# A state-space scan whose second half's output products move from VectorE to GpSimd, with products in place and more buffers

## The edit

Each state now takes its two halves in different ways. Half 0 keeps its output product on VectorE; half 1 has it on GpSimd, except for the last state. Both read C from a copy in SBUF (csb) that ScalarE makes, and write the product in place of the states. Decays and inputs have three buffers instead of two, and states four. The extra buffers lie where the raw feed-forward weights were, so VectorE waits for their quantization before it writes there. The softmax's normalization becomes a tensor_tensor with a broadcast operand, and the order of TensorE's work in a state is changed to match. The hunk with the names of the semaphores is left out.

```diff
--- before.py
+++ after.py
@@ -113,6 +113,11 @@
         w2_raw = part(area, 2048, 2048)
         xin = part(area, 4096, NH * B * (L + TAPS - 1)).rearrange("p (h b l) -> p h b l", h=NH, b=B)
         w1q, w2q = (b.bitcast(BF16) for b in bsb)
+        spare = [part(area, 1024 * i, 1024) for i in range(4)]
+        decays = [lb[0], lb[1], spare[0]]
+        dbus = [lb[2], lb[3], spare[1]]
+        states = [lb[4], lb[5], spare[2], spare[3]]
+        csb = [lb[6], lb[7]]
 
         cw = small[:, 0:8].rearrange("p (h k) -> p h k", h=NH)
         cb, dtb, dsk = small[:, 8:10], small[:, 10:12], small[:, 12:14]
...
@@ -324,12 +329,26 @@
             pool.wait_ge(s["du_first"], 1)
             pool.wait_ge(s["du_ready"], 1)
 
-            for m in range(STEPS):
+            def input_term(m):
                 n, h = m // NH, m % NH
                 pool.wait_ge(s["b_copied"], n + 1)
-                if m >= 2:
-                    pool.wait_ge(s["scan"], m - 1)
-                pool.tensor_tensor(lb[2 + h], bsb[n % 2], du[:, h, :], ALU.mult).then_inc(s["dbu"], 1)
+                if m >= 3:
+                    pool.wait_ge(s["scan"], m - 2)
+                pool.tensor_tensor(dbus[m % 3], bsb[n % 2], du[:, h, :], ALU.mult).then_inc(s["dbu"], 1)
+
+            def output_term(n):
+
+                pool.wait_ge(s["scan"], NH * n + 2)
+                pool.wait_ge(s["c_copied"], n + 1)
+                hs = states[(NH * n + 1) % 4]
+                pool.tensor_tensor(hs, csb[n % 2], hs, ALU.mult).then_inc(s["hc1"], 1)
+
+            for m in range(NH):
+                input_term(m)
+            for n in range(DS - 1):
+                for h in range(NH):
+                    input_term(NH * (n + 1) + h)
+                output_term(n)
 
             st.add(pool.iota(iota, [[1, P]], base=0, channel_multiplier=0, allow_small_or_imprecise_dtypes=True))
             st.add(pool.iota(t8[0], [[P, NT]], base=0, channel_multiplier=1, allow_small_or_imprecise_dtypes=True))
@@ -449,8 +468,9 @@
                 v.wait_ge(s["lnp"], c + 1)
                 v.tensor_tensor(halves(delta, c), halves(delta, c), lb[2 + c].rearrange("p (h t) -> p h t", h=NH), ALU.add).then_inc(s["delta_ready"], 1)
 
-            for i in range(2):
-                st.add(v.memset(lb[i].rearrange("p (b l) -> p b l", b=B)[:, :, 0:1], 0.0))
+            v.wait_ge(s["wquant"], 2)
+            for d in decays:
+                st.add(v.memset(d.rearrange("p (b l) -> p b l", b=B)[:, :, 0:1], 0.0))
             st.wait()
             v.sem_inc(s["sequence_starts"], 1)
@@ -459,7 +479,7 @@
 
             def finish_y(h, cols):
 
-                v.wait_ge(s["ysum"], STEPS - 1 + h)
+                v.wait_ge(s[f"ysum{h}"], DS)
                 v.wait_ge(s["z_ready"], NT)
                 st.link(v.scalar_tensor_tensor(out=u[:, h, cols], in0=u[:, h, cols], scalar=dsk[:, h:h + 1], in1=bank(4 + 2 * h, 2)[:, cols], op0=ALU.mult, op1=ALU.add))
                 v.tensor_tensor(du[:, h, cols], u[:, h, cols], z[:, h, cols], ALU.mult).then_inc(s["y_ready"], 1)
@@ -469,18 +489,19 @@
                 n, h = m // NH, m % NH
                 v.wait_ge(s["dbu"], m + 1)
                 v.wait_ge(s["dA"], m + 1)
-                v.tensor_tensor_scan(lb[4 + h], lb[h], lb[2 + h], 0.0, ALU.mult, ALU.add).then_inc(s["scan"], 1)
-
-                v.wait_ge(s["scan"], m + 1)
-                v.wait_ge(s["cmat"], n + 1)
-                if m >= 2:
-                    v.wait_ge(s["ysum"], m - 1)
-                v.tensor_tensor(lb[6 + h], bank(2, 2), lb[4 + h], ALU.mult).then_inc(s["hc"], 1)
+                if n >= 2:
+                    v.wait_ge(s[f"ysum{h}"], n - 1)
+                v.tensor_tensor_scan(states[m % 4], decays[m % 3], dbus[m % 3], 0.0, ALU.mult, ALU.add).then_inc(s["scan"], 1)
+
+                if h == 0 or n == DS - 1:
+                    v.wait_ge(s["scan"], m + 1)
+                    v.wait_ge(s["c_copied"], n + 1)
+                    v.tensor_tensor(states[m % 4], csb[n % 2], states[m % 4], ALU.mult).then_inc(s["hc0" if h == 0 else "hc_last"], 1)
 
                 if h == 0 and 1 <= n <= NT:
                     v.wait_ge(s["att_exp"], n)
                     st.link(v.reciprocal(arec[:, n - 1:n], asum[:, n - 1:n]))
-                    v.tensor_scalar(ex[:, (n - 1) % 2, :], ex[:, (n - 1) % 2, :], arec[:, n - 1:n], None, ALU.mult).then_inc(s["att_norm"], 1)
+                    v.tensor_tensor(ex[:, (n - 1) % 2, :], ex[:, (n - 1) % 2, :], arec[:, n - 1:n].broadcast_to([P, L]), ALU.mult).then_inc(s["att_norm"], 1)
                 if h == 1 and n < NT:
                     v.wait_ge(s["energy"], n + 1)
                     v.tensor_reduce(nmax[:, n:n + 1], ps[:, 0, 0:L], AX, ALU.max, negate=True).then_inc(s["att_max"], 1)
@@ -798,9 +819,9 @@
 
             def decay(m):
                 n, h = m // NH, m % NH
-                if m >= 2:
-                    act.wait_ge(s["scan"], m - 1)
-                act.activation(lb[h].rearrange("p (b l) -> p b l", b=B)[:, :, 1:L],
+                if m >= 3:
+                    act.wait_ge(s["scan"], m - 2)
+                act.activation(decays[m % 3].rearrange("p (b l) -> p b l", b=B)[:, :, 1:L],
                                delta[:, h, :].rearrange("p (b l) -> p b l", b=B)[:, :, 1:L],
                                ACT.Exp, scale=Aneg[:, h, n:n + 1]).then_inc(s["dA"], 1)
@@ -810,14 +831,24 @@
                     act.wait_ge(s["dbu"], NH * (n - 1))
                 act.copy(bsb[n % 2], bank(0, 2)).then_inc(s["b_copied"], 1)
 
+            def copy_c(n):
+                act.wait_ge(s["cmat"], n + 1)
+                if n >= 2:
+                    act.wait_ge(s["hc0"], n - 1)
+                    act.wait_ge(s["hc1"], n - 1)
+                act.copy(csb[n % 2], bank(2, 2)).then_inc(s["c_copied"], 1)
+
             copy_b(0)
+            copy_c(0)
             act.wait_ge(s["delta_ready"], 2)
             act.wait_ge(s["sequence_starts"], 1)
             decay(0)
             for n in range(DS):
+                if n + 1 < DS:
+                    copy_b(n + 1)
                 decay(NH * n + 1)
                 if n + 1 < DS:
-                    copy_b(n + 1)
+                    copy_c(n + 1)
                     decay(NH * n + 2)
                 if 1 <= n <= NT:
                     t = n - 1
@@ -1003,36 +1034,44 @@
             spread_b(1)
 
             pe.wait_ge(s["relu"], 2 * NH)
-            for m in range(STEPS):
-                n, h = m // NH, m % NH
-                pe.wait_ge(s["hc"], m + 1)
-                if h == 1 and n + 1 < DS:
+
+            def add_up(n, h):
+                for c in range(2):
+                    ins = pe.matmul(bank(4 + 2 * h + c), ident[:], states[(NH * n + h) % 4][:, c * 512:(c + 1) * 512], start=n == 0, stop=n == DS - 1)
+                ins.then_inc(s[f"ysum{h}"], 1)
+
+            for n in range(DS):
+                if n + 1 < DS:
+                    pe.wait_ge(s["c_copied"], n + 1)
                     spread(2, DS + n + 1, s["cmat"])
-                if h == 1 and NT <= n < DS - 2:
-                    if n == NT:
-                        pe.wait_ge(s["attT"], NT)
-                    spread_b(n + 2)
-                for c in range(2):
-                    ins = pe.matmul(bank(4 + 2 * h + c), ident[:], lb[6 + h][:, c * 512:(c + 1) * 512], start=n == 0, stop=n == DS - 1)
-                ins.then_inc(s["ysum"], 1)
-
-                if h == 0 and n < NT:
+                pe.wait_ge(s["hc0"], n + 1)
+                add_up(n, 0)
+
+                if n < NT:
                     pe.wait_ge(s["b_copied"], n + 2)
                     pe.matmul(ps[:, 0, 0:L], qT[:, n * P:(n + 1) * P], kT[:, (n // LT) * L:(n // LT + 1) * L], start=True, stop=True
                               ).then_inc(s["energy"], 1)
-                if h == 0 and 1 <= n <= NT:
+                if n >= 1:
+                    pe.wait_ge(s["hc1"], n)
+                    add_up(n - 1, 1)
+                if 1 <= n <= NT:
                     t = n - 1
                     pe.wait_ge(s["att_norm"], t + 1)
                     pe.wait_ge(s["b_copied"], n + 2)
                     for k in range(LT):
                         ins = pe.transpose(ps[:, 1, k * P:(k + 1) * P], ex[:, t % 2, k * P:(k + 1) * P], ident[:])
                     ins.then_inc(s["attT_ps"], 1)
-                if h == 1 and n < NT:
+                if n < NT:
 
                     pe.wait_ge(s["att_exp"], n + 1)
                     if n >= 1:
                         pe.wait_ge(s["attT"], n)
                     spread_b(n + 2)
+                elif n < DS - 2:
+                    pe.wait_ge(s["attT"], NT)
+                    spread_b(n + 2)
+            pe.wait_ge(s["hc_last"], 1)
+            add_up(DS - 1, 1)
 
             for t in range(NT):
                 pe.wait_ge(s["y_ready"], 2 + t // (NT // 2))
```

(2 more changed lines are left out.)

## The program it belongs to

```python
delta = softplus(dt_proj(dt_lo) + dt_proj_b)
A = -exp(A_log)
def step(state, xs):
    d_t, B_t, C_t, u_t = xs
    dA = exp(d_t[..., None] * A)
    state = state * dA + (d_t * u_t)[..., None] * B_t[:, None, :]
    y_t = einsum('ben,bn->be', state, C_t)
    return (state, y_t)
y = scan(step)                      # over the 256 positions
y = (y + D * u) * silu(z)
```

## The kernel as it stood

| what | us |
|---|---|
| median of 3 runs | 655.9 |
| lowest and highest run | 653.26, 658.07 |
| span of the profiled execution | 651.5 |
| VectorE busy in it | 453.6 (70%) |
| GpSimd busy in it | 317.8 (49%) |
| ScalarE busy in it | 234.0 (36%) |
| TensorE busy in it | 409.1 (63%) |

### One profiled run, no edit

One profiled execution on the slowest core, in us unless ns is written; L12 is line 12 of the kernel. 1 busy time (PEld: TensorE's weight loads), 2 busy tenths in 40 slices (PEclk: granted clock), 3 DMA queues, 4 the chain that ended last, 5 costly groups with the idle time before them and its releaser, 6 DMA issues.

```text
span 651.5 us, 8495 instructions
## 1 busy us (share of the span) xinstructions
PE 409.1 (63%) x1867; PEld 272.1 (42%) x1868; DVE 453.6 (70%) x1008; ACT 234.0 (36%) x463; POOL 317.8 (49%) x271
## 2 busy tenths in 40 slices
PE   6454767666667255686048999999998989300000
PEld 3121222222222123465037888888886768200000
DVE  4988999999999979886972555555553425863424
ACT  3695334434332177532533344434342333000000
POOL 4506463645454044200727776666664540377774
PEclk9785888877877858695557999999998988755555
DMA  8970000000000040479105666666689995333342
GB/s 258 317 215 1 1 0 0 1 0 1 1 0 0 24 105 1 98 150 306 44 0 133 190 195 176 175 166 173 169 126 127 147 117 117 96 112 115 112 121 81
DMA packets 57866, 67.93 MB, mean 104 GB/s; under 512 B 6587, under 2 KB 51315, under 8 KB 57843
## 3 DMA queue, kind: packets, MB, share of 16 engines
q1 hardware_dynamic: 48306, 42.46, 21.9%
q0 software_dynamic: 9536, 25.20, 20.6%
HBM read 48.77 MB, written 18.87 MB: 104 GB/s over the span
## 4 chain that ended last, share of the span: by engine, by line
PE 36%; DVE 28%; POOL 12%; DMA 11%; issue 7%; ACT 4%; SPq 1%; POOLq 0%; DVEq 0%; PEldq 0%
PE ps L1189 10%; DVE big L472 10%; POOL w L365 9%; DMA y_dram<-area 8%; PE ps L1209 8%; PE ps L1016 4%; PE ps L1178 4%; DVE big L478 3%; POOL big L332 2%; PE ps L991 2%; DVE area L688 2%; PE ps L1202 2%; DMA wgate<-in_L_ffn_w_gate_dram 1%; DVE big L405 1%; PE ps L1107 1%
## 5 line engine op out<-in xcount | busy, mean ns | idle before, releaser
L359 POOL DMA_INDIRECT area<-xln_dram,g x128 | 121.4, 948 | 79.5 <-PE ps L1178 61.9
L332 POOL TENSOR_TENSOR big<-w,big 128x1024 f32<-128x1024 f32 x32 | 78.2, 2447 | 73.4 <-DVE big L472 51.6
L1189 PE MATMUL ps<-w,area 128*128 x512 | 109.0, 337 | 0.0
L472 DVE TENSOR_TENSOR_SCAN big<-big 128x1024 f32<-128x1024 f32 x32 | 101.0, 3155 | 3.7 <-POOL big L332 3.7
L1016 PE MATMUL ps<-big,ident 128*128 128x512 f32 x128 | 82.7, 782 | 30.0 <-DVE big L478 30.0
L703 DVE TENSOR_TENSOR area<-ps,area 128x96 f32<-128x96 f32 x128 | 32.8, 256 | 84.1 <-ACT area L914 84.0
L1209 PE MATMUL ps<-big,area 96*128 x256 | 86.6, 421 | 0.0
L365 POOL DMA_INDIRECT w<-y_dram,g x64 | 61.8, 966 | 46.9 <-DMA y_dram<-area 27.7
L1189 PEld LDWEIGHTS ps<-w,area 128*128 128x128 f32 x512 | 83.7, 197 | 0.6 <-issue 0.3
L908 ACT COPY area<-ps 128x256 f32<-128x256 f32 x128 | 47.7, 373 | 98.7 <-PE ps L1178 98.7
L715 DVE COPY area<-ps 128x256 f32<-128x256 f32 x128 | 53.6, 419 | 31.4 <-DMA y_dram<-area 30.1
(11 more groups left out here) (221 smaller groups left out, 601.6 us busy)
## 6 DMA issues: line engine op xcount, KB each, us to landing
y_dram<-area SPq DMA_DIRECT2D x128, 128.0 KB
w<-in_L_ffn_w_dram SPq DMA_DIRECT2D x16, 768.0 KB, 9.5
big<-in_L_ffn_w_dram SPq DMA_DIRECT2D x4, 1536.0 KB, 10.4
area<-in_L_ffn_w_dram SPq DMA_DIRECT2D x2, 1024.0 KB, 10.3
area<-xln_dram,g POOLq DMA_INDIRECT x128, 3.7
xt<-in_x_dram SPq DMA_DIRECT2D x1, 1024.0 KB, 6.0
xln_dram<-area SPq DMA_DIRECT2D x1, 1024.0 KB, 6.6
w<-y_dram,g POOLq DMA_INDIRECT x64, 2.8
```

Of the source, the lines that this page charges most:

```text
L332: pool.tensor_tensor(lb[2 + h], bsb[n % 2], du[:, h, :], ALU.mult).then_inc(s["dbu"], 1)
L359: pool.indirect_dma_start(g_buf[i % GATHERS], None, xln_dram, bass.IndirectOffsetOnAxis(ap=idx[:, i:i + 1], axis=0)).then_inc(gathered[i % ...
L472: v.tensor_tensor_scan(lb[4 + h], lb[h], lb[2 + h], 0.0, ALU.mult, ALU.add).then_inc(s["scan"], 1)
L1189: ins = pe.matmul(ps[:, 2 + n % 2, 0:I2], gT_buf[n % 2][:, k * P:(k + 1) * P], w13[:, bass.ds(e * (KH * I2) + k * I2, I2)], start=k == 0, ...
```

## Expected

The prediction took the scan stage to be bound by VectorE and GpSimd excluding each other on a shared resource: 655.9 + 35 + 21 - 3 = 709 us, 8 in 10 between 692 and 720.

## On the chip

Run time went up by 6.0%.

The changed kernel takes 694.4 us (median of 4 runs, 689.26 to 695.47) against 655.8 us before (also 4 runs): ratio 1.0597, 95% interval 1.0541 to 1.0653, slower by 38.6 us. The forecast was 709 with a range from 692 to 720. The span of the profiled execution is 692.0 us against 651.5.

The account below looks back on a forecast made before the run.

Parts of the forecast that it names:

- scan and GpSimd product exclude each other: Scan stage, second half: the two never run together, so the 4.65 us period is their sum, 2.35 + 2.28.
- a VectorE product with two SBUF operands joins them: Scan stage: seventeen output products left on VectorE, now reading only SBUF, are excluded too; 17 x 1.22 = 21 us become serial.
- one scan that waited for GpSimd: Scan issued at 152.36 during GpSimd's product (to 153.69) took 3.48 us, against 2.28 with GpSimd idle.
- one product ahead of the scan stage: VectorE product issued at 51.20 took 3.10 us, waiting for GpSimd's product that ended at 53.21.
- both engines side by side: Scan-stage rival: exclusion covers only part of such instructions, 16 x 7.05 instead of 16 x 9.3, about 620 us; faster: 0.03.
- only the scan excluded: Scan-stage rival: the scan excludes but the SBUF product does not, about 688 us; no chance of its own given.
- ScalarE's copies and TensorE's sums: Scan stage: the copies, about 1 us each, and the sums fit in the period.
- the length of a turn: Scan stage: excluded work for two steps grows from 9.3 to 3 x 2.35 + 2 x 2.28 + 1.22 = 12.8 us.
- 35 + 21: Scan stage: fifteen output products moved to GpSimd add 35 us; seventeen on VectorE, read from SBUF, add 21 us.
- those were not what ended last: Scan stage: the third and fourth buffers remove waits for buffers, but these waits did not set the end.
- only 3 us were given back: Scan stage, half with the attention work: 3 us subtracted for gaps there.

## Looking back

### Why the prediction was right in direction and too high in size

**The main cause.** The change put more work onto a resource that VectorE and GpSimd hold in turns: fifteen output products of the scan on GpSimd, and seventeen on VectorE that now read both operands from SBUF. The scan stage took 191.4 instead of 153.6 us. It handles sixteen states in two halves each; in a state after the attention work (a late state) every scan, GpSimd product and VectorE product ends 2.14 to 2.21 or 1.08 us after the one before it on the other engine, 11.86 us for six of them, against 9.30 for a state with four. With VectorE's seventeen products read from PSUM again, and TensorE's next C put behind them, the kernel took 677.5 instead of 694.4 us. With GpSimd's fifteen products on half their columns, the other half left without the factor C, it gained 16.3 us. By those runs the seventeen cost 16.9 us, and the fifteen, at twice the gain of half of them, some 33 us if the other half costs the same. The sum of about 50 is more than the 38.6 measured. What is left, about 11 us, was given back by the new buffers and order together, if these costs add; it is a difference, and no run measured it by itself.

The Trainium skill, "SBUF — State Buffer", section "Who interferes with whom", says that a VectorE instruction with two SBUF inputs contends with a GpSimd instruction that reads SBUF, that one with at most one SBUF input, outside the 2-port perf modes, does not, and that the shared port pair behind this is an exclusive lock. This case agrees: 1.23 us beside GpSimd with C in PSUM, a record of 3.18 with C in SBUF.

**Right: scan and GpSimd product exclude each other, and a VectorE product with two SBUF operands joins them.** The forecast took this from one scan that waited for GpSimd and from one product ahead of the scan stage. The rivals that it named, both engines side by side (620 us) and only the scan excluded (688 us), did not come: 694.4 us lies nearer to the second than to the forecast, but VectorE's product from SBUF did wait, and where it read PSUM again, so that of VectorE's work on the states only the scan was excluded, the kernel took 677.5 us. ScalarE's copies and TensorE's sums fitted in the late half, as forecast: VectorE and GpSimd were busy there for 59.2 and 59.4 of 59.4 us.

**Too high: the length of a turn.** The forecast summed 3 x 2.35 + 2 x 2.28 + 1.22 = 12.83 us for a state, by the records of instructions that nobody held up, where the same lengths gave 9.26 before: 3.57 us more. In a dense sequence of turns the same instructions end 2.14 to 2.21 and 1.08 us apart: 11.86 us measured, 2.56 more than before. For the added products that makes 15 x 2.14 + 17 x 1.08 = 50 us instead of the forecast's 35 + 21 = 56, so 6 of the 15 us by which the forecast was too high. The rest lies in the four turns that were there before. That their lone lengths gave 9.26 us for a state that took 9.30 was luck: the state held shorter turns and a wait.

**Wrong step: "those were not what ended last", of the waits for buffers.** The old period of 4.65 us for half a state was read as 2.35 + 2.28, turns without a gap, and so only 3 us were given back for the new buffers. In the next two steps of the kernel before the ends tell another sum:

```profile
155.98 2.35 POOL L332 TENSOR_TENSOR big<-w,big 128x1024 f32<-128x1024 f32 x1 [2.29 <-DVE big L472]
157.01 3.47 DVE L472 TENSOR_TENSOR_SCAN big<-big 128x1024 f32<-128x1024 f32 x1
```

The scan ahead ended at 155.84, GpSimd's product at 158.33, 2.49 later, the scan at 160.48, 2.15 later. GpSimd was not yet queued when the scan ended; it waited for the scan's semaphore, because both input buffers were taken. That is 0.35 us a step over a dense sequence of 2 x 2.15. With a third input buffer alone the period fell to 4.30 us, so in the late half this wait did end last. For the whole kernel that buffer alone gave nothing (656.9 us, ratio 1.0014): the half with the attention work lost what the late half gained, since GpSimd then stood up to 9.0 us for ScalarE's copy of B. The changed kernel has the buffer too, and there a late state can be rebuilt from the parts: 8.60 with the buffer, + 1.08 for one product on VectorE, + 2.14 for one on GpSimd = 11.82 of the 11.86 measured. By this working it is the term that was most off: about 50 us were added, the stage grew by 37.8, and some 12 us came back instead of 3.

**Not isolated: what came back in the half with the attention work.** The forecast gave back 3 us there and nothing elsewhere. The changed kernel's states there take 12.57 us against 10.08, 2.49 more, where the two added turns of a state are 1.08 + 2.14 = 3.22; so 0.73 us a state came back, about 6 us over eight states, and 0.66 in a late state. A third input buffer alone does not explain it in that half, since it made those states longer in the kernel before (10.55 us); no run shows what does. One line of the change lies in this half alone: the softmax's normalization, as a tensor_tensor, ends 0.28 us after the GpSimd product that it waits for (92.98 after 92.70), where the old form, if it waited, ended 0.15 after it (124.52 after 124.37). No run put the old form back.

**What stays open.** With the fifteen products on VectorE from SBUF, 683.0 us, a late state was 0.3 us longer than the turns alone (11.04 against 10.7); the trace shows GpSimd waiting for ScalarE's copy of B then, but no run took that wait away.

### What to carry to other kernels

Before moving an elementwise product from VectorE to GpSimd, look whether the two already take turns: a record that is longer than the same instruction alone and ends a fixed time after one on the other engine. If they do, moving the work makes it longer (2.14 us here instead of 1.08; with the fifteen products back on VectorE the kernel took 683.0 instead of 694.4 us), and copying an operand from PSUM to SBUF puts an instruction into the queue that had been outside it. Sum such a stage by the distance of ends in a dense stretch, not by the lengths of lone records, and leave busy shares out, since they count the waiting.

### What the runs showed of the hardware

An instruction that is already queued behind the other engine's finishes sooner after it than its own lone length: the scan 2.14 instead of 2.28 us, GpSimd's product 2.14 to 2.21 instead of 2.35, VectorE's product 1.08 instead of 1.23. It looks as if a part of each instruction, 0.14 to 0.21 us here, overlaps with the other's end; no row shows which part. It is lost when the waiter comes by a semaphore: then GpSimd's product ended 2.49 us after the scan.

Not only products of two tensors wait. In the kernel before, the softmax's normalization, a tensor_scalar of 128x256 in SBUF with one scalar for each partition, took 0.35 us alone (at 112.72) and had a record of 1.28 us beside GpSimd's product (at 123.24), ending 0.15 us after it.
